# A third place for the even chunks' splits, and a new order of work between a graph layer and a loop of 64 expert chunks

## The chip, the core and the metric

The kernel runs on one core of a Trainium2 chip. Its engines work side by side, each through its own program in order: TensorE (PE) with its weight loads (PEld), VectorE (DVE), ScalarE (ACT), GpSimd (POOL), and SyncE (SP), which here only issues transfers. They hand work to each other through counting semaphores. The metric is the time of one execution on the device in microseconds (us); lower is better.

## The reference, cut to what matters

```python
# x: (1354, 256), adj: (1354, 1354) of 0 and 1
def _L0_gnn_ref(x, adj, ...):
    mask = (adj > 0).astype(x.dtype)
    agg = mask @ x / jnp.maximum(deg, 1.0)
    combined = concat(x @ W_self + b_self, agg @ W_nb + b_nb)
    return relu(combined @ W_comb + b_comb)

def _L0_ffn_ref(x, positions, scales, value_weight, out_W, out_b):   # 128 experts, value_weight (128, 256, 256)
    distances = norm(x[:, :, None, :] - positions)
    interactions = scales / (distances + 0.1)
    attn = softmax(interactions, axis=-1)
    out = einsum('btn,btd,nde->bte', attn, x, value_weight)
    return out @ out_W.T + out_b

x = x + _L0_gnn_ref(_layernorm(x), adj, ...)
x = x + _L0_ffn_ref(_layernorm(x), ...)
```

## The kernel before, in words

The 1354 tokens stand in 11 tiles of 128 rows (tile 10 has 74). The 128 experts are taken two at a time, as 64 chunks of 128 x 1024 values. Each float32 product is made of three matmuls: both operands are split into a high part, which ACT writes by a copy into a rounded type, and a low part, which POOL writes by a subtraction (DVE does some in the first stage); the three are high by high, high by low, low by high.

Tiles 0 to 2 are plain: each chunk is multiplied with them directly (`plain_products`, lines 1228 to 1230). Tiles 3 to 10 form four sets of two tiles, and each set with a chunk is one 2 x 2 block product done with seven products instead of eight (`set_products`, lines 1247 to 1249); for that POOL and ACT make mixed blocks of the chunk (`mix_experts`, `high_mix`, `low_mix`) beside the raw ones (`high_raw`, `low_raw`), and mixed blocks of the tokens (`mix_tokens`, `high_mixed_tokens`, `low_tokens`). DVE multiplies the seven results by the attention weights and adds them into accumulators in four instructions per set (lines 969 and 970; `add_first` makes the first expert's two, `add_second` the second's). The blocks of even and odd sets lie at opposite ends of the PSUM memory and meet in one bank, so the seventh product of a set waits until DVE has done three quarters of the set before (`set_rear`), and the first product until DVE has finished the set before that one (`set_added`). ACT scales the plain results (line 720) and POOL adds them (line 418).

A chunk's splits have two places: `v_hi0` and `v_lo0` for even chunks, and for odd chunks the memory of the combined weights `w12` and of `y_lo`, which are free after the graph layer. A place can be written again when the last set of the chunk before has been multiplied. When a split is finished (`v_made`), SP issues the load of the chunk that comes two later into the raw buffer.

The order is written out by hand, per engine. The stage of interest lies between the graph layer's last aggregated tiles (s = 8, 9, 10 in the loops over `TILES`) and the loop over chunks. For each tile t it needs, in this chain: aggregation and residual (DVE), moments, deviation by a square root (ACT), normalising (ACT), turning (PE), copies into `xs` and `t_hi` (ACT, `turned_tokens`, lines 669 and 671), cross products with the positions (PE, `cross_products`), square and root of the distance (ACT, `distances`, lines 682 and 685), the interaction (DVE, `interactions`, lines 1005 to 1007), the exponential with its sum (ACT, `exponent`, line 707), the reciprocal of the sum (DVE, `invert_total`, line 999) and the scaled weights (ACT, `weights`, line 713). ACT needs one function table for square roots and another for exponentials (`ACT_TABLE_LOAD`). Beside it PE starts on chunks 0 and 1 with a ramp of eight sets in the order `RAMP` = (0,0), (1,0), (0,1), (1,1), (2,0), (3,0), (2,1), (3,1), each pair being (set, chunk); six plain products are laid between them. They are numbered from 0 here: set 3 of the ramp is (1,1), set 5 is (3,0). From chunk 2 on the loop repeats two chunks per pass. In a chunk of the loop each set is followed by one plain product or half of one.

Of the kernel before, what the change touches and what calls it, by code (L numbers as in the profile page):

```python
# [63 lines left out]
def gnn_ffn(nc, x, adj, W_self, b_self, W_nb, b_nb, W_comb, b_comb,  # L64
# [22 lines left out]
    with ctx:  # L87
# [72 lines left out]
        v_hi = [v_hi0[:], w12.rearrange("p s k (b n c) -> p (s k b) n c", n=PAIR, c=P)]  # L160
        v_lo = [v_lo0[:], flat(y_lo)[:, 0:16 * P].rearrange("p (b n c) -> p b n c", b=8, n=PAIR)]
# [196 lines left out]
        def _(pool):  # L358
# [44 lines left out]
            def low_raw(b, parts=1):  # L403
                for n in range(parts):
                    e = slice(n * PAIR // parts, (n + 1) * PAIR // parts)
                    nc.gpsimd.tensor_tensor(v_lo[b][:, 0:4, e].rearrange("p j n c -> p n j c"),  # L406
                                            v_raw[:, b, e].rearrange("p n (j c) -> p n j c", j=4),
                                            v_hi[b][:, 0:4, e].bitcast(F32).rearrange("p j n c -> p n j c"),
                                            ALU.subtract)

            def low_mix(b, parts=1):
                for n in range(parts):
                    at, hi = slice(n * 4 // parts, (n + 1) * 4 // parts), slice(4 + n * 4 // parts, 4 + (n + 1) * 4 // parts)
                    last = nc.gpsimd.tensor_tensor(v_lo[b][:, hi], v_mix[:, at], v_hi[b][:, hi].bitcast(F32), ALU.subtract)  # L414
                last.then_inc(v_made, 1)
# [36 lines left out]
            low_raw(0)  # L452
# [3 lines left out]
            low_mix(0)  # L456
            pool.wait_ge(rest_in, 16 * REST_LOADS)
            for s in range(TILES):
# [29 lines left out]
            for t in range(EARLY_RESIDUALS // 2):  # L488
                residual(t)
# [8 lines left out]
            low_raw(0)  # L498
            pool.wait_ge(v_hi_mix, 3)
            low_mix(0)  # L500
            for t in range(2):
# [3 lines left out]
            with nc.Fori(1, CHUNKS // 2 - 1, engines=[mybir.EngineType.Pool]) as i:  # L505
                for b in range(2):
# [16 lines left out]
                    low_raw(1 - b)  # L523
# [15 lines left out]
            low_raw(1)  # L539
# [41 lines left out]
        def _(act):  # L581
# [6 lines left out]
            def high_raw(b):  # L588
# [197 lines left out]
            for t in (0, 1, 2):  # L786
                weights(t)
# [631 lines left out]
```

## Time and profile before

| | us |
|---|---|
| median of 3 runs | 1020.13 (1019.84 to 1020.68) |
| the profiled execution, its own time | 1018.67 |
| span of the profiled execution | 1016.9 |
| PE busy | 1001.0 |
| DVE busy | 906.6 |
| POOL busy | 772.5 |
| ACT busy | 358.1 |

The span reaches from the first to the last recorded instruction; the time of the execution holds about 1.8 us more. Times in a timeline are counted from the start of the span. A group such as x4 lists several equal instructions in one row, and its duration is the time that they took together. Two instructions of one engine in a row often overlap a little in the record, so the distance between two starts is the better measure of what one costs its engine. The square bracket tells how long the engine sat idle before the instruction and who ended that.

### The profile page before, as it was taken

How to read it: one execution, taken by the hardware profiler on the slowest of the kernel's cores; microseconds unless marked ns; L12 is line 12 of the kernel's file. 1: busy time of each engine (PE TensorE's matmuls, PEld its weight loads, DVE VectorE, ACT ScalarE, POOL GpSimd, SP SyncE). 2: the span in 40 equal slices, each digit the busy share in tenths (PEclk: the TensorE clock that was granted, in tenths of full speed). 3: DMA queues.
4: the chain of work that ended last, by engine and by line, in shares of the span. 5: the costliest groups of instructions: out<-in, count | busy, mean ns of one | idle time of the engine just before them, and what ended most of it. 6: DMA issues, size and time to landing. Idle time of an engine off the chain costs nothing.

```text
span 1016.9 us, 20546 instructions
## 1 busy us (share of the span) xinstructions
PE 1001.0 (98%) x7200; PEld 936.6 (92%) x7200; DVE 906.6 (89%) x1271; ACT 358.1 (35%) x756; POOL 772.5 (76%) x672
## 2 busy tenths in 40 slices
PE   8998999999999999999999999999999999999997
PEld 7897899999999999999999999999999999999996
DVE  5888899999999999999999999999999999999996
ACT  3668433333233332333323333233332333323322
POOL 3447788777787777877778777787777877778764
PEclk9999999999999999999999999999999999999999
DMA  7420011111110111111111111110111111111001
GB/s 248 165 66 22 22 41 41 22 40 41 41 41 23 39 41 41 41 24 38 41 41 41 23 39 41 41 41 26 36 41 41 41 25 37 41 41 41 21 1 56
DMA packets 23573, 45.66 MB, mean 45 GB/s; under 512 B 1830, under 2 KB 5306, under 8 KB 23556
## 3 DMA queue, kind: packets, MB, share of 16 engines
q1 hardware_dynamic: 22980, 44.39, 14.6%
q10 hardware_dynamic: 576, 1.05, 0.4%
q8 instruction: 10, 0.16, 0.1%
q14 instruction: 7, 0.06, 0.0%
HBM read 44.05 MB, written 1.39 MB: 45 GB/s over the span
## 4 chain that ended last, share of the span: by engine, by line
PE 91%; DVE 5%; ACT 2%; DMA 1%; issue 1%; SPq 0%; DVEq 0%; ACTq 0%
PE ps L1248 20%; PE ps L1249 20%; PE ps L1247 20%; PE ps L1229 9%; PE ps L1230 9%; PE ps L1228 9%; DMA b_cols<-in_L_gnn_b_nb_dram 1%; DVE attn L1006 1%; PE ps L1385 1%; PE ps L1186 1%; DVE normed L970 1%; PE ps L1188 1%; PE ps L1187 1%; DVE mask L941 1%; ACT attn L707 0%
## 5 line engine op out<-in xcount | busy, mean ns | idle before, releaser
L970 DVE SCALAR_TENSOR_TENSOR skip<-ps,attn_cur,skip 128x640 f32<-128x640 f32 x496 | 404.3, 878 | 38.1 <-PE ps L1249 38.1
L970 DVE SCALAR_TENSOR_TENSOR normed<-ps,attn_cur,normed 128x640 f32<-128x640 f32 x496 | 399.0, 875 | 37.7 <-PE ps L1249 37.7
L720 ACT ACTIVATE adj_sb<-ps,attn_cur 128x256 f32<-128x256 f32 x374 | 157.3, 472 | 599.1 <-PE ps L1230 589.8
L418 POOL TENSOR_TENSOR early<-early,adj_sb 128x512 f32<-128x512 f32 x189 | 233.6, 1236 | 163.3 <-ACT adj_sb L720 163.3
L1247 PE MATMUL ps<-v_hi,t_hi 128*128 128x256 f32 x896 | 252.5, 282 | 3.0 <-ACT attn L682 2.8
L1248 PE MATMUL ps<-y_lo,t_hi 128*128 128x256 f32 x896 | 253.1, 282 | 0.0
L1247 PE MATMUL ps<-w,t_hi 128*128 128x256 f32 x896 | 250.5, 280 | 1.2 <-DVE normed L970 0.5
L1248 PE MATMUL ps<-v_lo,t_hi 128*128 128x256 f32 x896 | 251.5, 281 | 0.0
L1249 PE MATMUL ps<-v_hi,t_lo 128*128 128x256 f32 x896 | 251.5, 281 | 0.0
L1249 PE MATMUL ps<-w,t_lo 128*128 128x256 f32 x896 | 251.4, 281 | 0.0
L1247 PEld LDWEIGHTS ps<-v_hi,t_hi 128*128 128x128 f32 x896 | 168.7, 188 | 9.5 <-ACT attn L682 3.0
L1247 PEld LDWEIGHTS ps<-w,t_hi 128*128 128x128 f32 x896 | 169.9, 190 | 8.0 <-POOL y_lo L414 0.9
L1248 PEld LDWEIGHTS ps<-v_lo,t_hi 128*128 128x128 f32 x896 | 168.8, 188 | 5.8
L1248 PEld LDWEIGHTS ps<-y_lo,t_hi 128*128 128x128 f32 x896 | 168.7, 188 | 5.7
L1249 PEld LDWEIGHTS ps<-v_hi,t_lo 128*128 128x128 f32 x896 | 168.9, 188 | 0.0
L1249 PEld LDWEIGHTS ps<-w,t_lo 128*128 128x128 f32 x896 | 168.5, 188 | 0.0
L406 POOL TENSOR_TENSOR y_lo<-v_raw,w 128x1024 fp32r<-128x1024 f32 x32 | 78.4, 2451 | 1.6 <-issue 1.6
L414 POOL TENSOR_TENSOR v_lo<-v_mix,v_hi 128x1024 fp32r<-128x1024 f32 x32 | 77.0, 2407 | 3.3 <-ACT v_hi L593 3.3
L406 POOL TENSOR_TENSOR v_lo<-v_raw,v_hi 128x1024 fp32r<-128x1024 f32 x32 | 77.0, 2405 | 3.3 <-ACT v_hi L589 3.3
L414 POOL TENSOR_TENSOR y_lo<-v_mix,w 128x1024 fp32r<-128x1024 f32 x32 | 78.8, 2462 | 0.0
L1230 PE MATMUL ps<-v_hi,t_lo 128*128 128x512 f32 x192 | 76.0, 396 | 0.0
L1229 PE MATMUL ps<-v_lo,t_hi 128*128 128x512 f32 x192 | 76.0, 396 | 0.0
(160 smaller groups left out, 1369.5 us busy)
## 6 DMA issues: line engine op xcount, KB each, us to landing
v_raw<-_L_ffn_value_weight_dram SPq DMA_DIRECT2D x64, 512.0 KB, 3.7
adj_sb<-in_adj_dram SPq DMA_DIRECT2D x10, 677.0 KB, 5.4
x_sb<-in_x_dram SPq DMA_DIRECT2D x2, 512.0 KB, 7.2
out_dram<-b_rep SPq DMA_DIRECT2D x6, 128.0 KB, 1.8
early<-in_L_gnn_W_comb_dram ACTq DMA_DIRECT2D x2, 256.0 KB, 7.3
adj_sb<-in_adj_dram SPq DMA_DIRECT2D x1, 391.4 KB
early<-in_L_gnn_W_self_dram ACTq DMA_DIRECT2D x1, 256.0 KB, 4.3
early<-in_L_gnn_W_nb_dram ACTq DMA_DIRECT2D x1, 256.0 KB, 5.8
```

The source lines that it names most:

```text
L406: nc.gpsimd.tensor_tensor(v_lo[b][:, 0:4, e].rearrange("p j n c -> p n j c"), v_raw[:, b, e].rearrange("p n (j c) -> p n j c", j=4), v_hi[ ...
L414: last = nc.gpsimd.tensor_tensor(v_lo[b][:, hi], v_mix[:, at], v_hi[b][:, hi].bitcast(F32), ALU.subtract)
L418: return nc.gpsimd.tensor_tensor(plain_acc[:, t], plain_acc[:, t], scaled[t], ALU.add)
L720: last = nc.scalar.activation(to[:, e].rearrange("p (j c) -> p j c", j=2), src[:, e], ACT.Copy, scale=cols(e))
L941: nc.vector.tensor_scalar(mask[0:r, i % 2, 0:T], adj_sb[0:r, i % ADJ_RING, :], 0.0, None, ALU.is_gt)\
L970: return nc.vector.scalar_tensor_tensor(a, five_at(q, h, e, r), scalar(r, t, e), a, ALU.mult, ALU.add)
L1228: nc.tensor.matmul(dst, hi, vh, start=(k == 0), stop=False)
L1229: nc.tensor.matmul(dst, hi, vl, start=False, stop=False)
L1230: last = nc.tensor.matmul(dst, lo, vh, start=False, stop=(k == K - 1))
L1247: nc.tensor.matmul(dst, hi, vh, start=True, stop=False)
L1248: nc.tensor.matmul(dst, hi, vl, start=False, stop=False)
L1249: last = nc.tensor.matmul(dst, lo, vh, start=False, stop=True)
```

## The change

It gives chunk 2's and all later even chunks' splits a third place (the memory of `y_hi` for the high parts and of `maskT` for the low ones, both free once the graph layer is done); chunk 0 alone keeps `v_hi0` and `v_lo0`. It parts `distances` into `squares` and `roots`, and puts the squares of tiles 8 and 9 among the exponentials. It moves the copies of turned tile 9 ahead of the exponentials of tiles 5 and 6, and those of tiles 1 and 2 behind the distances of tile 10. On POOL the whole low split of chunk 1 comes before tile 10's work, the last set's low tokens come behind chunk 2's mix, and the eight early residuals behind chunk 2's split. On DVE the interaction of tile 7 moves behind set 1 of the ramp, those of tiles 9 and 10 behind set 2, and set 3 ahead of the last two inversions. On PE tile 10 is turned after three products of set 2, and the plain products are spread so that the last set has one, too. In full but for renamed arguments:

```diff
+        v_hi = [flat(y_hi)[:, 0:16 * P]..., w12.rearrange(...), v_hi0[:]]
+        v_lo = [maskT.rearrange("p s j c -> p (s j c)")[:, 0:16 * P]..., flat(y_lo)[:, 0:16 * P]..., v_lo0[:]]
+        CHUNK_0 = 2
 # POOL
                 if s == 9:
                     pool.wait_ge(agg, TILES)
-                    pool.wait_ge(inter, 8)
+                    pool.wait_ge(inter, 7)
                     pool.wait_ge(v_hi_raw, 2)
-                    low_raw(1)
-                if s == LAST:
+                    low_raw(1, 1)
                     pool.wait_ge(v_hi_mix, 2)
                     low_mix(1)
...
             mix_tokens(SETS - 1)
             pool.wait_ge(inter, TILES)
-            for t in range(EARLY_RESIDUALS // 2):
-                residual(t)
-            low_tokens(SETS - 1)
             pool.wait_ge(v_in[0], 32)
             mix_experts(2)
-            for t in range(EARLY_RESIDUALS // 2, EARLY_RESIDUALS):
-                residual(t)
+            low_tokens(SETS - 1)
             pool.wait_ge(v_hi_raw, 3)
-            low_raw(0)
+            low_raw(0, 0)
             pool.wait_ge(v_hi_mix, 3)
             low_mix(0)
+            for t in range(EARLY_RESIDUALS):
+                residual(t)
 # ACT
                     for t in (3, 4):
                         exponent(t)
+                    turned_tokens(9)
                     negate(5, 7)
-                    for t in (5, 6, 0):
-                        exponent(t)
-                    turned_tokens(9)
-                    exponent(1)
                     for t in (3, 4):
                         weights(t)
-                    exponent(2)
+                    squares(8)
+                    for t in (5, 6):
+                        exponent(t)
+                    squares(9)
+                    exponent(0)
+                    for t in (5, 6):
+                        weights(t)
                 else:
                     deviation()
-                    for t in (5, 6):
-                        weights(t)
-                    distances(8)
+                    roots(8)
+                    weights(0)
                     norm()
 
-            distances(9)
-            for t in (0, 1, 2):
-                weights(t)
+            roots(9)
             turned_tokens(LAST)
             high_mixed_tokens(SETS - 2)
             distances(10)
+            first_plain(0)
+            for t in (1, 2):
+                exponent(t)
             exponents(7, 9)
-            first_plain(0)
-            exponents(9, 10)
-            exponents(10, 11)
-            for t in (7, 8):
+            for t in (1, 2):
                 weights(t)
             first_plain(1)
             high_mixed_tokens(SETS - 1)
+            for t in (7, 8):
+                weights(t)
+            exponents(9, 10)
+            exponents(10, 11)
+            first_plain(2)
             for t in (9, 10):
                 weights(t)
-            first_plain(2)
+            act.wait_ge(v_in[0], 32)
+            act.wait_ge(agg, TILES)
+            high_raw(0, 0)
+            act.wait_ge(v_mixed, 3)
+            high_mix(0)
...
-            act.wait_ge(v_in[0], 32)
-            act.wait_ge(set_done, RAMP.index((3, 0)) + 1)
-            high_raw(0)
-            act.wait_ge(v_mixed, 3)
-            high_mix(0)
 # DVE
-                if s in (8, LAST):
+                if s == 8:
                     interactions(s - 3)
                 if s == LAST:
-                    for t in (3, 4, 5, 6, 0, 1):
+                    for t in (3, 4):
                         invert_total(t)
 
                     dve.wait_ge(set_done, 2)
                     dve.wait_ge(attn_made, 2)
                     add_first(0, 0, ramp_weights(0), True)
-                    invert_total(2)
+                    for t in (5, 6):
+                        invert_total(t)
+                    add_second(0, 0, ramp_weights(0))
+                    invert_total(0)
...
-            add_second(0, 0, ramp_weights(0))
             dve.wait_ge(second_done, 1)
             ramp_set(1)
-            for t in range(8, TILES):
+            for t in (7, 8):
                 interactions(t)
-            for t in (7, 8):
+            ramp_set(2)
+            for t in (1, 2, 7, 8):
                 invert_total(t)
-            ramp_set(2)
+            for t in (9, 10):
+                interactions(t)
+            ramp_set(3)
             for t in (9, 10):
                 invert_total(t)
-            for n in range(3, 8):
+            for n in range(4, 8):
                 ramp_set(n)
 # PE
             set_products(1, CHUNK_0, None, (0, 1, 2, 3, 6))
             cross_products(9)
             pe.wait_ge(dist2, LAST - 1)
             set_products(1, CHUNK_0, None, (4, 5)).then_inc(second_done, 1)
-            turn_tile(LAST)
             pe.wait_ge(v_made, 2)
             set_products(0, 1, 2, range(0, 3))
+            turn_tile(LAST)
+            set_products(0, 1, 2, range(3, 6))
             cross_products(LAST)
-            set_products(0, 1, 2, range(3, 6))
             pe.wait_ge(dist2, TILES)
             plain_products(0, CHUNK_0)
             set_products(0, 1, 2, range(6, 7))
 
             ramp_set(3, 1, 0)
-            pe.wait_ge(plain_scaled, 2)
-            plain_products(2, 0)
+            ramp_set(4, 2, 0)
             for t in range(PLAIN):
-                ramp_set(4 + t, t, 1)
-            ramp_set(7)
+                ramp_set(5 + t, t, 1)
```

## Rows read from the trace of the kernel before

**Rows 1.** The page: part 1, and part 4 by engine

```profile
PE 1001.0 (98%) x7200; PEld 936.6 (92%) x7200; DVE 906.6 (89%) x1271; ACT 358.1 (35%) x756; POOL 772.5 (76%) x672
...
PE 91%; DVE 5%; ACT 2%; DMA 1%; issue 1%; SPq 0%; DVEq 0%; ACTq 0%
```

**Rows 2.** Busy us (and starts x) per engine by stretch, then clock, DMA

```profile
75.00:100.00 25.00, 20.20 (x151) 18.45 (x151) 21.91 (x59) 20.73 (x60) 18.26 (x24) 0.93 0.08 22
250.00:500.00 250.00, 250.00 (x1807) 235.57 (x1806) 228.52 (x285) 81.60 (x162) 199.97 (x158) 1.00 0.13 36
```

**Rows 3.** Timeline of PE: start, duration, instruction, [idle before, and who ended it]

```profile
90.07 0.33 PE L1201 MATMUL ps<-pos_norm,shares 64*128 64x128 f32 x1 [1.04 <-ACT t_hi L671]
...
93.87 0.38 PE L1247 MATMUL ps<-v_hi,t_hi 128*128 128x256 f32 x1 [2.83 <-ACT attn L682]
...
111.31 0.28 PE L1247 MATMUL ps<-v_hi,t_hi 128*128 128x256 f32 x1
...
115.18 0.28 PE L1247 MATMUL ps<-v_hi,t_hi 128*128 128x256 f32 x1
...
122.19 0.38 PE L1247 MATMUL ps<-w,t_hi 128*128 128x256 f32 x1 [0.51 <-DVE normed L970]
...
125.44 0.39 PE L1247 MATMUL ps<-v_hi,t_hi 128*128 128x256 f32 x1
```

**Rows 4.** Busy time of single microseconds; PEclk is the granted clock

```profile
94.00:95.00 1.00, 1.00 (x6) 0.99 (x6) 0.95 (x2) 0.97 (x4) 1.00 (x1) 0.59 0.00 0
...
97.00:98.00 1.00, 1.00 (x8) 0.95 (x6) 1.00 (x3) 0.52 (x2) 0.92 (x2) 0.71 0.69 53
```

**Rows 5.** Timeline of ACT

```profile
87.91 0.19 ACT L707 ACTIVATION_READ_ACCUMULATOR attn<-attn,neg_max 128x1 f32 x1
...
89.39 0.36 ACT L669 ACTIVATE early<-ps 128x256 f32<-128x256 f32 x1
...
91.39 1.28 ACT L734 ACT_TABLE_LOAD   x1
...
92.89 0.68 ACT L713 ACTIVATE attn<-attn,total 128x128 f32<-128x128 f32 x2
93.47 0.35 ACT L682 ACTIVATE attn<-ps,z_norm 128x128 f32<-128x128 f32 x1
```

**Rows 6.** Timeline of DVE

```profile
87.92 0.19 DVE L1005 TENSOR_SCALAR attn<-attn 128x128 f32<-128x128 f32 x1
...
91.08 1.68 DVE L969 TENSOR_SCALAR skip<-ps,attn 128x640 f32<-128x640 f32 x2 [0.48 <-ACT attn L713]
...
95.33 1.68 DVE L969 TENSOR_SCALAR skip<-ps,attn 128x640 f32<-128x640 f32 x2 [0.38 <-PE ps L1249]
...
98.50 0.63 DVE L1005 TENSOR_SCALAR attn<-attn 128x128 f32<-128x128 f32 x1
...
100.38 0.95 DVE L1006 RECIPROCAL attn<-attn 128x128 f32<-128x128 f32 x1
...
101.58 0.94 DVE L1006 RECIPROCAL attn<-attn 74x128 f32<-74x128 f32 x1
...
106.31 3.24 DVE L970 SCALAR_TENSOR_TENSOR skip<-ps,attn,skip 128x640 f32<-128x640 f32 x4
```

**Rows 7.** Timeline of POOL

```profile
93.77 2.38 POOL L414 TENSOR_TENSOR y_lo<-v_mix,w 128x1024 fp32r<-128x1024 f32 x1
...
97.78 1.28 POOL L435 TENSOR_TENSOR t_lo<-early,t_hi 128x512 fp32r<-128x512 f32 x1
...
102.93 2.83 POOL L446 TENSOR_TENSOR x_sb<-x_sb,b_out_bc 128x256 f32<-128x256 f32 x4 [1.62 <-DVE peak L1007]
106.80 1.30 POOL L435 TENSOR_TENSOR t_lo<-early,t_hi 128x512 fp32r<-128x512 f32 x1 [1.04 <-ACT t_hi L675]
108.05 0.76 POOL L398 TENSOR_TENSOR v_mix<-v_raw 128x256 f32<-128x256 f32 x1
...
111.09 2.83 POOL L446 TENSOR_TENSOR x_sb<-x_sb,b_out_bc 128x256 f32<-128x256 f32 x4
```

More of the change, by code:

```diff
@@ L401, in mix_experts, with low_raw, low_mix @@
                 nc.gpsimd.tensor_tensor(v_mix[:, 3], v_mix[:, 1], raw_block(b, B21), ALU.subtract).then_inc(v_mixed, 1)
[L403 to L415, printed above, removed]
+            def low_raw(b, to):
+                nc.gpsimd.tensor_tensor(v_lo[to][:, 0:4].rearrange("p j n c -> p n j c"),
+                                        v_raw[:, b].rearrange("p n (j c) -> p n j c", j=4),
+                                        v_hi[to][:, 0:4].bitcast(F32).rearrange("p j n c -> p n j c"), ALU.subtract)
+            def low_mix(to):
+                nc.gpsimd.tensor_tensor(v_lo[to][:, 4:8], v_mix[:], v_hi[to][:, 4:8].bitcast(F32), ALU.subtract)\
+                  .then_inc(v_made, 1)
             def add_plain(t):
@@ L451, in _ @@
             pool.wait_ge(v_hi_raw, 1)
-            low_raw(0)
+            low_raw(0, CHUNK_0)
             pool.wait_ge(pos_hi_made, 1)
@@ L455, in _ @@
             pool.wait_ge(v_hi_mix, 1)
-            low_mix(0)
+            low_mix(CHUNK_0)
             pool.wait_ge(rest_in, 16 * REST_LOADS)
@@ L538, in _ @@
             pool.wait_ge(v_hi_raw, c + 2)
-            low_raw(1)
+            low_raw(1, 1)
             pool.wait_ge(v_hi_mix, c + 2)
@@ L585, in deviations, with high_raw, high_mix @@
                 nc.scalar.activation(std[:, groups[g]], mv[:, groups[g], 1], ACT.Sqrt, bias=eps[:]).then_inc(std1, 1)
-            def high_raw(b):
-                nc.scalar.activation(v_hi[b][:, 0:4].rearrange("p j n c -> p n j c"),
+            def high_raw(b, to):
+                nc.scalar.activation(v_hi[to][:, 0:4].rearrange("p j n c -> p n j c"),
                                      v_raw[:, b].rearrange("p n (j c) -> p n j c", j=4), ACT.Copy).then_inc(v_hi_raw, 1)
-            def high_mix(b):
-                nc.scalar.activation(v_hi[b][:, 4:8], v_mix[:], ACT.Copy).then_inc(v_hi_mix, 1)
+            def high_mix(to):
+                nc.scalar.activation(v_hi[to][:, 4:8], v_mix[:], ACT.Copy).then_inc(v_hi_mix, 1)
             act.dma_start(w_self, W_self.rearrange("(p k) o -> p k o", k=K)).then_inc(w_self_in, 16)
@@ L655, in _ @@
                     act.wait_ge(v_in[0], 16)
-                    high_raw(0)
+                    high_raw(0, CHUNK_0)
                 if t == 11:
                     act.wait_ge(v_mixed, 1)
-                    high_mix(0)
+                    high_mix(CHUNK_0)
             def turned_tokens(t):
@@ L683, in distances, with roots @@
                                      bias=z_norm[0:r, t:t + 1]).then_inc(dist2, 1)
+            def roots(t):
+                r = rows(t)
                 act.wait_ge(dist2, t + 1)
@@ L691, in distances @@
                     root.then_inc(dist, 1)
+            def distances(t):
+                squares(t)
+                roots(t)
             def negate(a, b):
@@ L753, in _ @@
                         act.wait_ge(proj, TILES)
-                        high_raw(1)
+                        high_raw(1, 1)
                     norm()
@@ L849, in _ @@
                     act.wait_ge(set_done, c * SETS)
-                    high_raw(1)
+                    high_raw(1, 1)
                     act.wait_ge(v_mixed, c + 2)
@@ L1260, in first_set @@
                 pe.wait_ge(weights_act, 7)
-                set_products(0, 0, None, range(0, 4))
+                set_products(0, CHUNK_0, None, range(0, 4))
                 pe.wait_ge(maskT_made, 2 * TILES)
-                set_products(0, 0, None, range(4, 7))
+                set_products(0, CHUNK_0, None, range(4, 7))
             pe.wait_ge(shares_made, 1)
@@ L1306, in _ @@
                     last.then_inc(weights_turned, 1)
+            split_at = (CHUNK_0, 1)
             def ramp_set(n, t=None, b=0):
@@ L1313, in ramp_set @@
                 pe.wait_ge(xT2_lo, tiles_of(q)[1] + 1)
-                set_products(q, c, n, range(0, 6))
+                set_products(q, split_at[c], n, range(0, 6))
                 if t is not None:
                     pe.wait_ge(plain_scaled, b * PLAIN + t)
-                    plain_products(t, b)
-                set_products(q, c, n, range(6, 7))
+                    plain_products(t, split_at[b])
+                set_products(q, split_at[c], n, range(6, 7))
             pe.wait_ge(v_made, 1)
```

21 lines of the change are left out of this document (10 added, 11 removed).

## The prediction

> **What bounds the kernel now.** I read the page first. TensorE (PE) is busy 98% of the span and carries 91% of the chain that ended last [rows 1]. Then the busy time by stretch: in the long loop over chunks PE shows no idle time at all (250.00 of 250.00 us), while between 75 and 100 us it is idle for 4.8 of 25 us [rows 2]. So the change, which edits the stage between the graph part and the loop, can only matter by when that stage hands over. PE's timeline names the holes: 1.04 us waiting for ScalarE (ACT) to copy turned tile 9, 2.83 us waiting for the square of tile 8, and near the end 0.51 us for VectorE (DVE) [rows 3]; a short one waits for chunk 1's low split, which POOL ends at 96.15 [rows 7]. After the two large holes PE's granted clock fell to the lower of its two levels (1.2 of 2.4 GHz) from about 94.0 to 97.4 us: the mean is 0.59 in the first of those microseconds and 0.71 in the last, so it changed within both [rows 4]. From the seventh product of the first loop set on (125.44 us) PE never waits. My measure is therefore one number: by how much that point moves. Removing every hole and the slow clock would be worth some 6 us (4.4 for the three holes by name, and half of the 3.4 us of slow clock): an outer bound.
>
> **ACT, the early part.** Nothing is edited ahead of the exponential of tile 4, whose accumulator read starts at 87.91; the next ACT instruction issues at 88.00. New order: two copies of tile 9 (0.53, from the 89.39 copy to the 89.92 that follows them), one negation (0.22), the weights of tiles 3 and 4 (two issue in 0.58), then the square of tile 8 [rows 5]. 88.00 + 0.53 + 0.22 + 0.58 = 89.33; the second weight ends some 0.1 later. So DVE's first accumulation starts near 89.5 instead of 91.08, and PE finds tile 9 copied at 88.6, before its products end at 88.9: the 1.04 hole goes. The square of tile 8 ends near 89.7, while PE is at the cross product of tile 9 until 89.6: the 2.83 hole goes too. What is late next is chunk 1's low split and the first sums: POOL runs its two passes back to back from 88.0 (2.36 + 2.38, 0.04 overlapped) and ends at 92.7 instead of 96.15 [rows 7], DVE ends set 0 at 92.9. PE is idle from 90.6 to 93.0, a hole of 2.4 us in place of 3.9.
>
> The price of a square among exponentials no row shows, since all eleven stand among square roots. Its issue costs 0.27 to 0.38 by the neighbours [rows 5], or, were its table not loaded, two table loads of 1.28 each time. I take 0.28, as copies and scalings mixed with exponentials load nothing. The Trainium skill (ScalarE: Activation LUTs, "Table sets: the hidden batching unit") says that cheap functions such as relu stand in every set; by that rule the low end holds.
>
> **DVE, which I take to be the new bound.** Two accumulations 1.59, two inversions 0.13, two more accumulations 1.58: 92.8, then an inversion. The deviation of tile 10 comes later than before, as weights 5 and 6 wait for the inversions at 91.3: the table load starts at 92.0 instead of 91.39 [rows 5], so rstd is ready at 93.6 and set 1 starts at 93.87, against 95.33 before [rows 6]: 1.46 us gained. Set 1 takes 3.17 and ends at 97.04. Now interactions 7 and 8 follow; tile 7 stood at 87.9 before, where DVE otherwise waited. Undisturbed one takes 1.4 (1.2 from tile 9 to tile 10, whose additions ACT makes, and 0.2 for the addition); at 98.50 it took 1.88, because its addition (0.19 alone, 0.63 there) lasted until the POOL instruction of 97.78 ended [rows 6, 7]. In the new order the same POOL instruction, the low split of the third set's mixed tokens, starts near 96.6 to 97.0, just ahead of tile 7's addition at 97.04. I take 2.2 for tile 7 and 1.7 for tile 8, together 3.9 (2.9 if never held, 4.2 if held twice): set 2 starts at 100.9 (99.9 to 101.2). The Trainium skill (SBUF — State Buffer, "SBUF: two separate sides") states that DVE and GpSimd share one port pair under a lock held for a whole instruction; the trace agrees, 0.63 against 0.19, and the rule speaks against this change, as it puts tile 7 beside that instruction.
>
> Set 2 takes 3.18, four inversions 0.3, interactions 9 and 10 each 1.2 [rows 6]: 100.9 + 5.88 = 106.8. So interactions end 3.9 us later than now (102.85), and set 3 starts at 106.8 against 106.31. Against the whole change, DVE is no further at set 3 than it was: the 1.46 us go to tile 7's interaction (1.4) and to POOL.
>
> **POOL.** The wait for all eleven interactions stays ahead of chunk 2's mix, and the low split of the last set's mixed tokens now stands behind that mix. Before, POOL passed this wait at 102.93 and made that split at 106.80; now 106.8 + 0.16 + 3.04 (mix, 108.05 to 111.09) + 1.30 = 111.3 [rows 7]. PE's set 5 (last quarter of the tokens, chunk 0) waits for it.
>
> **PE.** It finishes set 4's first six products and the last plain product of chunk 0 near 107.7, waits for DVE's third quarter of set 3 (106.8 + 2.42 = 109.2), does the seventh, and waits again until 111.35: about 3.1 us idle between 107.7 and 111.35. From there three sets with one plain product each, 3.87 apiece (111.31 to 115.18 between equal products [rows 3]): 122.95, about where the loop begins now (122.99). The last ramp set is no longer bare, so its 0.51 hole goes, but the first loop set is bare as before and its seventh product waits for DVE: 0.27 + 2.42 + 0.04 after 122.95 = 125.7, against 125.44. **Sum: +0.2 us.** Bounds: set 2 at 99.9 gives 125.44 − 0.8; another 0.4 for tile 10's deviation not being late gives −1.2; held twice and 0.4 late at the top of the chain gives +0.9.
>
> **The third place.** Chunk 2's split no longer waits for set (3, 0): its high part moves from 116.1 to about 110.7, its low part ends near 116.5 instead of 122.0. PE wants it at 123, and there it waited for DVE, not for the split: worth nothing now, and if it had to be late it has 6 us of cover. Eight residual additions (5.7 us) move behind it, so POOL enters its loop near 124.4 against 124.26; chunk 3's split then has some 3.5 us before PE asks. The two weight loads that SP issues on finished splits go out about 3.4 and 5.5 us earlier; nobody waits for them. The loop keeps its instructions; only the address of one of two places changes, and PE, on its own bound there, reads the two existing places without idle time [rows 2].
>
> **Own time.** The profiled execution took 1018.67 us around a span of 1016.9; the median is 1020.13, 1.46 above. Nothing outside the span is edited, so +0.2 goes onto the median: 1020.3.
>
> **The rivals.**
> 1. *The clock falls again* (slower side). Two holes totalling 3.9 us with a few matmuls between cost the clock at 94 [rows 3, 4]; the new pair, 1.5 and 1.65 us about one group of three products, comes close. Some 3.4 us at the lower level lose half: 1.7, all of it handed on because PE has nothing to catch up with: 1022.0 (1021.6 to 1022.6). It decides when set 3 starts on DVE later than about 106, so that the two holes nearly join. For it: the likeness. Against it: the holes are shorter. The skill's TensorE: Matmul & The Clock Gate ("HAM oscillation — how this bites in real kernels") also has idle gaps throttling the clock. Chance 0.27.
> 2. *DVE is not held by POOL* and the wait shrinks: 1019.2 (1018.5 to 1019.6). The addition of tile 7 itself took 0.19 where POOL stood idle. Chance 0.15.
> 3. *The whole early gain is handed on*, because POOL's tokens or DVE's set 3 are not what PE waits for: the 2.4 us that the early holes still save, 1017.7. Against it stands the program order of POOL. Chance 0.05.
> 4. *The square is not in the exponential's table*: four more loads of 1.28 on ACT ahead of tile 10's deviation put 5 us onto DVE's set 1: 1025. Chance 0.04.
>
> **How the numbers follow.** The forecast has 0.49, with its own range 1019.5 to 1021.2. A measurement of this kernel tells 0.2% (2.0 us) from no change: faster means under 1018.1, slower over 1022.2. Faster: rival 3 and a sliver of 2, 0.06. Slower: half of rival 1 and rival 4 with a little of the forecast, 0.20. The rest, 0.74, is within. The range 1018.7 to 1022.6 leaves out rivals 3 and 4 and the edges of 1 and 2, under 0.2.
>
> **What would show it.** Right: DVE's first accumulation at 89.5; set 1 at 93.9; interaction 7 with an addition of over 0.6; the last interaction at 106.8; POOL's last token split ending at 111.3 with PE idle behind it; the first loop set near 123. The PE clock between 111 and 115 settles rival 1. Wrong: PE passing set 5 before 110, or a table load between the square of tile 8 and the weights of tile 6.

## The result

| | before | changed |
|---|---|---|
| median of 20 runs, us | 1019.94 | 1022.03 |
| the profiled execution, us | 1018.67 | 1019.50 |
| its span, us | 1016.9 | 1017.7 |
| start of ACT's exponential of tile 3 | 87.21 | 86.01 |
| seventh product of the first loop set | 125.44 | 126.14 |
| the same, counted from that exponential | +38.23 | +40.13 |

The changed kernel is slower: ratio 1.0021, with a 95% interval of 1.0015 to 1.0027, or 2.1 us. One run of the changed kernel took over 3 ms and is left out of the comparison. Its profiled execution is the shortest of its runs, in part because its first transfers landed earlier (the loads of x after 6.1 us at the median instead of 7.2): all that stands before the change ran 1.2 us ahead of the trace of before. So the two traces are laid on each other at the exponential of tile 3 on ACT, which stands just ahead of the first edit on ACT, and a time with a plus sign counts from there. Laid so, the loop begins 1.90 us later than before, and behind that point both traces need the same (891.5 and 891.6 us to the end of the span).

ACT in the trace of after (start, duration, instruction), to be held against [rows 5]:

```profile
86.80 0.36 ACT L664 ACTIVATE early<-ps 128x256 f32<-128x256 f32 x1
...
88.15 0.35 ACT L677 ACTIVATE attn<-ps,z_norm 128x128 f32<-128x128 f32 x1
88.40 0.39 ACT L709 ACTIVATE attn<-attn,neg_max 128x128 f32<-128x128 f32 x1
...
89.18 0.35 ACT L677 ACTIVATE attn<-ps,z_norm 128x128 f32<-128x128 f32 x1
...
90.83 1.28 ACT L736 ACT_TABLE_LOAD   x1
92.13 0.29 ACT L736 ACTIVATE std<-mv,eps 74x1 f32<-74x1 f32 x1
```

The copy of tile 9 comes directly behind tile 4's exponential, and the squares of tiles 8 and 9 (line 677) stand between exponentials with no table load beside them: 0.24 to 0.25 us from the start of one to the next exponential. The first load is the one at 90.83, for the deviation.

DVE in the trace of after, the counterpart of [rows 6]:

```profile
88.34 1.68 DVE L975 TENSOR_SCALAR skip<-ps,attn 128x640 f32<-128x640 f32 x2 [1.25 <-ACT attn L715]
...
92.76 1.68 DVE L975 TENSOR_SCALAR skip<-ps,attn 128x640 f32<-128x640 f32 x2
...
95.94 0.88 DVE L1011 TENSOR_SCALAR attn<-attn 128x128 f32<-128x128 f32 x1
...
98.06 0.48 DVE L1011 TENSOR_SCALAR attn<-attn 128x128 f32<-128x128 f32 x1
...
99.78 3.25 DVE L976 SCALAR_TENSOR_TENSOR skip<-ps,attn,skip 128x640 f32<-128x640 f32 x4
...
105.58 3.25 DVE L976 SCALAR_TENSOR_TENSOR skip<-ps,attn,skip 128x640 f32<-128x640 f32 x4
```

The first accumulation starts at +2.33 (before +3.87) and set 1 at +6.75 (before +8.12). Then tile 7's addition takes 0.88 and tile 8's 0.48, set 2 starts at +13.77, and set 3 at +19.57, where it started at +19.10 before. POOL, the counterpart of [rows 7]:

```profile
89.11 2.40 POOL L413 TENSOR_TENSOR y_lo<-v_mix,w 128x1024 fp32r<-128x1024 f32 x1
...
95.47 1.27 POOL L434 TENSOR_TENSOR t_lo<-early,t_hi 128x512 fp32r<-128x512 f32 x1
...
105.74 0.74 POOL L402 TENSOR_TENSOR v_mix<-v_raw 128x256 f32<-128x256 f32 x1 [6.75 <-DVE peak L1013]
...
108.74 1.26 POOL L434 TENSOR_TENSOR t_lo<-early,t_hi 128x512 fp32r<-128x512 f32 x1
```

The low split of the third set's mixed tokens runs from 95.47 to 96.74, over the start of tile 7's addition. Then POOL waits 6.75 us for the last interaction, mixes chunk 2, and ends the last set's token split at 110.00 (+23.99). And PE, against [rows 3], and below it stretches of one microsecond, against [rows 4] (busy share of PE, PEld, DVE, ACT and POOL, then the granted clock):

```profile
91.87 0.36 PE L1258 MATMUL ps<-w,t_hi 128*128 128x256 f32 x1 [2.33 <-DVE skip L976]
...
108.09 0.39 PE L1258 MATMUL ps<-v_hi,t_hi 128*128 128x256 f32 x1 [1.14 <-DVE skip L976]
...
110.11 0.36 PE L1258 MATMUL ps<-v_hi,t_hi 128*128 128x256 f32 x1 [1.40 <-POOL t_lo L434]
...
126.14 0.38 PE L1258 MATMUL ps<-y_hi,t_hi 128*128 128x256 f32 x1 [0.50 <-DVE normed L976]
```

```profile
111.00:112.00 1.00, 1.00 (x8) 1.00 (x7) 1.00 (x2) 0.53 (x1) 1.00 (x1) 0.56 0.00 0
...
113.00:114.00 1.00, 1.00 (x5) 0.90 (x4) 0.00 (x0) 0.00 (x0) 1.00 (x2) 0.50 0.00 0
114.00:115.00 1.00, 1.00 (x4) 0.74 (x4) 0.00 (x0) 0.00 (x0) 1.00 (x1) 0.73 0.00 0
115.00:116.00 1.00, 1.00 (x9) 0.94 (x8) 0.13 (x1) 0.56 (x2) 1.00 (x2) 1.00 0.00 0
```

The two early holes are one of 2.33 us, and the clock stays up behind it. But two new ones stand at 108.09 (1.14, for DVE's set 3) and 110.11 (1.40, for POOL's split). At 111.1 the granted clock falls to the lower level (0.50, or 1.2 GHz), for 3.4 us: a microsecond with a mean of 0.56 has spent about an eighth of itself at 1.00 and the rest at 0.50. Set 5 with its plain product and seventh takes 5.48 us (110.11 to 115.59) instead of 3.87: 1.61 us lost.

### The profile page after: what moved, and what is told of

Its sections match the earlier page's. It is cut to its first block, busy times and chain, and to the rows that moved or that the text cites. A ratio compares the mean times of both kernels' runs of the same rounds, so it can differ in the third digit from the quotient of the medians.

```text
span 1017.7 us, 20546 instructions
## 1 busy us (share of the span) xinstructions
PE 1000.6 (98%) x7200; PEld 936.8 (92%) x7200; DVE 906.1 (89%) x1271; ACT 358.2 (35%) x756; POOL 770.7 (76%) x672
## 4 chain that ended last, share of the span: by engine, by line
PE 92%; DVE 5%; ACT 1%; DMA 1%; issue 1%; POOL 0%; ACTq 0%; DVEq 0%
PE ps L1259 20%; PE ps L1260 20%; PE ps L1258 20%; PE ps L1240 9%; PE ps L1239 9%; PE ps L1241 9%; DVE attn L1012 1%; PE ps L1396 1%; DMA early<-in_L_gnn_W_comb_dram 1%; PE ps L1197 1%; PE ps L1199 1%; PE ps L1198 1%; DVE mask L947 1%; DVE skip L976 0%; PE ps L1289 0%
## 5 line engine op out<-in xcount | busy, mean ns | idle before, releaser
L1258 PE MATMUL ps<-y_hi,t_hi 128*128 128x256 f32 x868 | 244.0, 281 | 0.5 <-DVE normed L976 0.5
L1260 PE MATMUL ps<-y_hi,t_lo 128*128 128x256 f32 x868 | 244.4, 282 | 0.0
L1259 PE MATMUL ps<-maskT,t_hi 128*128 128x256 f32 x868 | 244.4, 282 | 0.0
L1258 PEld LDWEIGHTS ps<-y_hi,t_hi 128*128 128x128 f32 x868 | 164.1, 189 | 6.3 <-DVE normed L976 0.7
L1259 PEld LDWEIGHTS ps<-maskT,t_hi 128*128 128x128 f32 x868 | 163.7, 189 | 5.3
L1260 PEld LDWEIGHTS ps<-y_hi,t_lo 128*128 128x128 f32 x868 | 164.0, 189 | 0.0
L1240 PE MATMUL ps<-y_lo,t_hi 128*128 128x512 f32 x192 | 76.2, 397 | 0.0
L1239 PE MATMUL ps<-w,t_hi 128*128 128x512 f32 x192 | 76.0, 396 | 0.0
L1241 PE MATMUL ps<-w,t_lo 128*128 128x512 f32 x192 | 75.8, 395 | 0.0
L408 POOL TENSOR_TENSOR maskT<-v_raw,y_hi 128x1024 fp32r<-128x1024 f32 x31 | 75.0, 2419 | 0.6 <-ACT y_hi L584 0.6
```

The costliest lines, as they stand in the source:

```text
L408: nc.gpsimd.tensor_tensor(v_lo[to][:, 0:4].rearrange("p j n c -> p n j c"), v_raw[:, b].rearrange("p n (j c) -> p n j c", j=4), v_hi[to][: ...
L1239: nc.tensor.matmul(dst, hi, vh, start=(k == 0), stop=False)
L1240: nc.tensor.matmul(dst, hi, vl, start=False, stop=False)
L1241: last = nc.tensor.matmul(dst, lo, vh, start=False, stop=(k == K - 1))
L1258: nc.tensor.matmul(dst, hi, vh, start=True, stop=False)
L1259: nc.tensor.matmul(dst, hi, vl, start=False, stop=False)
```

## The experiments

Most edit the changed kernel; one edits the kernel before, one fills a hole in a kernel of these runs, and one is the changed kernel again. Ratios are to the kernel before on the same chip; the granted clock of a whole run is its mean over the span. The runs were made on four chips. In each of their traces, that of the unedited changed kernel included, the loop takes 0.9 to 1.5 us more than in the two traces of the result (875.5 to 876.0 us against 874.5 and 874.6, from its first seventh product to PE's first wait behind it); why is not known. So traces are compared up to the start of the loop, and times with runs on the same chip.

### The last token split ahead of chunk 2's mix

```diff
             pool.wait_ge(inter, TILES)
+            low_tokens(SETS - 1)
             pool.wait_ge(v_in[0], 32)
             mix_experts(2)
-            low_tokens(SETS - 1)
```

> Only POOL's order differs from the changed kernel: the low split of the last set's mixed tokens stands ahead of chunk 2's mix, still behind the wait for all interactions. Times are counted from the start of ACT's exponential of tile 3 (87.21 in the trace of before, 86.01 in that of after). Theory A, POOL's mix holds up set 5 and the two idle holes around it cost the clock: the split ends at +21.0 instead of +24.0, set 5 starts when DVE has finished set 3, +22.9 instead of +24.1; the second hole shrinks from 1.40 to about 0.3 us, the granted clock stays at its upper level, and 1.2 + 1.6 us come back: ratio to before 0.9993. Theory B, the clock falls from the first hole alone: only 1.2 us come back, 1.0009. Theory C, the loss lies in the third place and the loop: 1.0021 as with the change, with set 5 earlier all the same.

Measured: ratio 0.9997 (0.9988 to 1.0006). PE's timeline of this kernel, whose exponential of tile 3 starts at 87.00:

```profile
109.09 0.39 PE L1258 MATMUL ps<-v_hi,t_hi 128*128 128x256 f32 x1 [1.14 <-DVE skip L976]
...
109.97 0.36 PE L1258 MATMUL ps<-v_hi,t_hi 128*128 128x256 f32 x1 [0.27 <-DVE skip L976]
...
124.45 0.39 PE L1258 MATMUL ps<-y_hi,t_hi 128*128 128x256 f32 x1 [0.50 <-DVE normed L976]
```

Set 5 starts at +22.97 as theory A had it; the second hole is 0.27, and the clock reads its upper level until PE's work is done. The loop's first seventh product starts at +37.45, 2.68 us ahead of the changed kernel. Not all of that reaches the end: in the loop's first chunk PE waits once more for ACT (0.24), and the loop takes 0.4 us more than in the later trace of the unedited changed kernel. And of eleven timed runs three had a mean clock of 1.000, the others 0.995 to 0.998, so that in most of them it still fell somewhere. POOL's order is a cause; C is out, and in this trace B's fall behind the first hole alone did not come.

### The hole at set 5 filled

```diff
             ramp_set(4, 2, 0)
+            pe.wait_ge(plain_scaled, 3)
+            for _ in range(5):
+                nc.tensor.matmul(plain_bank, t_hi[:, t_plain(2, 0)], v_hi[CHUNK_0][:, 0:2]..., start=True, stop=True)
```

> The changed kernel with five extra matmuls on PE between set 4 and set 5, once the plain result of tile 2 has been read; their result is overwritten by the next plain product. They take 5 x 0.235 = 1.2 us of a hole of 1.40, so no wait changes: set 5 starts at +24.1 after the exponential of tile 3, as in the changed kernel. Theory A, the clock falls because of the two holes: it stays up, set 5 takes 3.87 instead of 5.48 us, ratio to before 2.1 - 1.6 = 0.5 us, 1.0005. Theory C, the loss has nothing to do with the clock: 1.0021. If the five matmuls are too little work to keep the clock: the slow stretch stays and the time too.

Measured: ratio 1.0002 (0.9993 to 1.0011), nearer to A's 1.0005 than to C's 1.0021. In this trace (exponential at 86.54) the clock fell behind the early hole, from 94.4 on, and set 5 starts half a microsecond later than forecast; but at set 5 the clock stays up:

```profile
109.13 0.39 PE L1258 MATMUL ps<-v_hi,t_hi 128*128 128x256 f32 x1 [1.31 <-DVE skip L976]
...
111.19 0.36 PE L1258 MATMUL ps<-v_hi,t_hi 128*128 128x256 f32 x1 [0.27 <-issue]
```

```profile
113.00:114.00 1.00, 1.00 (x8) 0.91 (x7) 0.15 (x1) 0.00 (x0) 1.00 (x1) 1.00 0.00 0
```

Set 5 starts at +24.65 and takes 3.85 us to its end (111.19 to 115.04 with its seventh product) instead of 5.48. The work was more, and the edit's own wait, for a scaling that ACT ends before, held nobody; what differs at set 5 is the clock.

### Interactions of tiles 9 and 10 behind set 3

```diff
+            ramp_set(3)
             for t in (9, 10):
                 interactions(t)
-            ramp_set(3)
```

> The changed kernel with DVE's interactions of tiles 9 and 10 behind set 3 of the ramp instead of ahead of it; POOL still waits for them before chunk 2's mix and the last token split. Theory A, POOL's chain sets set 5: the interactions end 3.2 us later, so the split ends at about +27.2 and set 5 starts there although DVE has finished set 3 at +20.4; the hole in PE grows to over 5 us, with a slow clock behind it: +3.2 us against the changed kernel, ratio to before about 1.0052. Theory D, DVE's set 3 is what PE waits for: set 5 starts near +21, 3 us earlier, and the ratio falls to 0.998 or below.

Measured: ratio 1.0047 (1.0030 to 1.0064), near A's 1.0052. Exponential at 86.79; PE and POOL:

```profile
114.63 0.55 PE L1258 MATMUL ps<-v_hi,t_hi 128*128 128x256 f32 x1 [6.30 <-issue]
```

```profile
110.28 0.72 POOL L402 TENSOR_TENSOR v_mix<-v_raw 128x256 f32<-128x256 f32 x1 [10.62 <-DVE peak L1013]
...
113.26 1.26 POOL L434 TENSOR_TENSOR t_lo<-early,t_hi 128x512 fp32r<-128x512 f32 x1
```

DVE starts set 4 at 111.08, so it had long finished set 3; PE still waits until POOL has made the split at 114.52 (+27.73), and its granted clock is at the lower level from 111.8, within the hole, to 118.6. The profile names no releaser for PE's wait; the split's end, 0.11 us ahead of PE's start, does. D is out: with the changed kernel's order on POOL, an earlier set 3 buys nothing.

### POOL kept away from tiles 7 and 8

```diff
             low_turned(LAST)
+            pool.wait_ge(inter, 9)
             low_tokens(SETS - 2)
```

> The changed kernel with one wait more on POOL: the low split of the third set's mixed tokens begins only when DVE has made the interactions of tiles 7 and 8. Theory A, those two are held by POOL's instructions: their additions take 0.2 each instead of 0.88 and 0.48, set 2 starts on DVE at +12.8 instead of +13.8, and all behind it, set 5 too, moves up by 1.0: ratio to before 1.0011, as the holes and the slow clock stay. Theory E, the two additions are slow for another reason, or set 2 waits for PE anyway: nothing moves, 1.0021.

Measured: ratio 1.0010 (1.0001 to 1.0019), the number that A had; but the changed kernel itself has measured 1.0021 and, in a later run below, 1.0013, so the ratio alone tells little. The trace (exponential at 86.43) confirms the one half of A and not the other:

```profile
96.36 0.21 DVE L1012 TENSOR_SCALAR attn<-attn 128x128 f32<-128x128 f32 x1
...
97.81 0.22 DVE L1012 TENSOR_SCALAR attn<-attn 128x128 f32<-128x128 f32 x1
...
99.99 3.26 DVE L977 SCALAR_TENSOR_TENSOR skip<-ps,attn,skip 128x640 f32<-128x640 f32 x4 [0.64 <-PE ps L1261]
```

The two additions take 0.21 and 0.22, so they were held by POOL's instructions. But set 2 starts at +13.56, not +12.8: in this execution the clock fell behind the early hole, at 93.1, PE made set 2's products late, and DVE waited 0.64 us. Set 5 moves up by nothing, to +24.21. The next kernel, which has this wait too and kept its clock there, shows set 2 at +12.84: 0.93 us on DVE is the price of the clash, and this run doesn't show it handed on to the loop.

### All three orders

POOL: the wait for tiles 7 and 8 as above, the last token split (and three residuals) ahead of the wait for all interactions. DVE and ACT:

```diff
             ramp_set(2)
             for t in (1, 2, 7, 8):
                 invert_total(t)
+            ramp_set(3)
             for t in (9, 10):
                 interactions(t)
-            ramp_set(3)
+            dve.wait_ge(attn_made, 9)
+            add_first(2, 4, ramp_weights(0), True)
             for t in (9, 10):
                 invert_total(t)
+            add_second(2, 4, ramp_weights(0))
 ...
             first_plain(2)
+            high_raw(0, 0)          # ahead of exponents(9, 10) and (10, 11)
+            high_mix(0)             # behind the first scale_plain
```

> The changed kernel with what the runs so far point to: POOL makes the last token split ahead of the wait for all interactions, and the third set's one behind tiles 7 and 8; DVE makes set 3 ahead of the interactions of tiles 9 and 10, and inverts those two tiles' sums in the middle of set 4; ACT puts chunk 2's raw high part ahead of the last exponentials and its mixed one behind the first plain scaling; three residuals move ahead. Times count from ACT's exponential of tile 3. Theory A, DVE's order and POOL's wait were what kept the early gain from the loop: set 5 starts at +20.2 instead of +24.1, no hole of over 1 us follows the first one, the clock stays up from +12 on, and the seventh product of the first loop set starts at +35.9 instead of +40.1 (before: +38.2): ratio 0.9978. Theory F, DVE simply has too much to do before the loop, in whatever order: that product starts at +38 or later, ratio 1.000.

Measured: the trace is theory A's, the times are not. Its span is 1014.9 and its execution took 1016.68; set 2 starts on DVE at +12.84, and the loop's first seventh product at +36.05 (exponential at 86.14):

```profile
98.98 3.26 DVE L980 SCALAR_TENSOR_TENSOR skip<-ps,attn,skip 128x640 f32<-128x640 f32 x4
```

```profile
91.99 0.36 PE L1265 MATMUL ps<-w,t_hi 128*128 128x256 f32 x1 [2.33 <-DVE skip L980]
...
122.19 0.39 PE L1265 MATMUL ps<-y_hi,t_hi 128*128 128x256 f32 x1 [0.50 <-DVE normed L980]
```

But the ratio is 0.9990 (0.9981 to 0.9999): of eleven runs the three with a mean clock of 1.000 have a median of 1018.4, and the six at 0.995 to 0.997 one of 1021.0. The early hole, 2.33 us as in the changed kernel, is left, so the suspicion is that the runs part by whether the clock falls behind it. The kernel with that hole filled, below, tests this.

### The third place alone, in the kernel before

```diff
+        v_hi = [y_hi's memory, w12's, v_hi0]; v_lo = [maskT's, y_lo's, v_lo0]; CHUNK_0 = 2
-            act.wait_ge(set_done, RAMP.index((3, 0)) + 1)
+            act.wait_ge(agg, TILES)          # high_raw(0) and high_mix(0) directly behind first_plain(2)
```

> The kernel before with the third place alone: chunk 2's split goes to the memory of y_hi and maskT, on ACT and POOL as soon as chunk 2's mix is made instead of after set (3, 0); no other order changes. The prediction's step: nobody waited for that split, so nothing moves: ratio 1.0000, chunk 2's low split ending some 5 us earlier on POOL, and the loop's products at 0.28 us from either place. Theory C, the new memory or the earlier split slows the loop: 1.001 or more. Theory G, the earlier split lets chunk 3's follow earlier and the loop start sooner: 0.999 or less.

Measured: ratio 1.0003 (0.9994 to 1.0012): nothing beyond some 0.9 us either way, as the prediction had it. The split ends earlier, by only 1.2 us in this trace, since four residuals stand before it on POOL here and the mix starts 2.1 us later (110.19 instead of 108.05); the loop's products take the same from either place (groups of the loop by line: busy us, mean ns of one | idle before):

```profile
118.38 2.40 POOL L418 TENSOR_TENSOR maskT<-v_mix,y_hi 128x1024 fp32r<-128x1024 f32 x1
```

```profile
L1253 PE MATMUL ps<-maskT,t_hi 128*128 128x256 f32 x834 | 235.0, 282 | 0.0
...
L1252 PE MATMUL ps<-y_hi,t_hi 128*128 128x256 f32 x833 | 234.0, 281 | 0.0
L1253 PE MATMUL ps<-y_lo,t_hi 128*128 128x256 f32 x814 | 229.7, 282 | 0.0
...
L1252 PE MATMUL ps<-w,t_hi 128*128 128x256 f32 x814 | 226.9, 279 | 0.0
```

This trace shows something else. It does all up to 93 us as the kernel before does, yet the clock, which fell there for 3.4 us [rows 4], stays down from 92.3 to 102.5:

```profile
92.00:93.00 1.00, 0.00 (x0) 0.00 (x0) 0.82 (x2) 0.99 (x3) 0.00 (x0) 0.64 0.00 0
...
97.00:98.00 1.00, 1.00 (x7) 1.00 (x6) 1.00 (x3) 0.52 (x1) 0.93 (x2) 0.50 0.67 74
...
102.00:103.00 1.00, 1.00 (x5) 0.78 (x4) 0.97 (x2) 0.99 (x4) 0.00 (x0) 0.74 0.00 0
```

Behind it the seventh product of the first loop set starts at 127.58, or +40.37 (the exponential of tile 3 stands at 87.21 as before): 2.14 us later than in the trace of before. The eleven runs beside before's show no such loss from the third place, so this is, as far as one trace can tell, what the long fall costs beyond the short one.

### The three orders and the early hole filled

```diff
             set_products(1, CHUNK_0, None, (4, 5)).then_inc(second_done, 1)
+            pe.wait_ge(dist2, LAST)
+            for _ in range(8):
+                nc.tensor.matmul(plain_bank, t_hi[:, t_plain(2, 0)], v_hi[CHUNK_0][:, 0:2]..., start=True, stop=True)
```

> The reordered kernel of the run before (all three orders) with eight extra matmuls on PE between set 1 and set 2, in the hole of 2.33 us that follows them; their result is overwritten by a later product. They take 8 x 0.235 = 1.9 us, so set 2 starts no later. The reordered kernel's single profile showed the upper clock throughout and the loop 2.2 us early, yet its runs spread from 1016.7 to 1021.8. Theory H, the clock falls in that early hole in many of the runs, and there PE is slow while DVE waits for set 2: with the hole filled the runs close up near the profile, ratio about 0.9977. Theory I, the spread comes from the transfers at the start: it stays, and the ratio remains 0.999.

Measured: ratio 0.9977 (0.9968 to 0.9985), what theory H had named, and the fastest of all: 1018.24 against 1020.30 for before beside it. All eleven runs have a mean clock of 1.000, and they lie between 1016.96 and 1018.79, so I is out. The step from 0.9990 is between two chips, and the two intervals overlap a little; that the early fall made it is read from the clocks of the runs (three of eleven at 1.000 without the fill, eleven with it), as the one trace without the fill has no fall. The hole before set 2 is 0.16 us and set 2's first product starts no later than without the fill (+5.86):

```profile
92.19 0.36 PE L1265 MATMUL ps<-w,t_hi 128*128 128x256 f32 x1 [0.16 <-DVE skip L980]
...
122.41 0.39 PE L1265 MATMUL ps<-y_hi,t_hi 128*128 128x256 f32 x1 [0.50 <-DVE normed L980]
```

### The early hole alone filled, in the changed kernel

The same eight matmuls with their wait, nothing else.

> The changed kernel with the same eight matmuls in its early hole and nothing else; their result is overwritten too. Theory A, in the changed kernel DVE and POOL set the pace after set 2, and only the clock's fall at set 5 costs: set 5 starts at +24.1 with the slow stretch behind it, the ratio stays near 1.0019 (at most 0.3 us better). Theory H applied here: the early hole's clock is what made it slower; the ratio falls to 1.001 or less.

Measured: ratio 1.0008 (1.0000 to 1.0017), which by itself lies on H's side, though its interval reaches A's. The trace speaks for A: set 5 starts at +24.18 (exponential at 86.18), with the fall behind it, and the mean clock of the runs is 0.998 or 0.999, which fits one fall each (3.4 us at half level is 0.0017 of the span).

```profile
110.36 0.55 PE L1258 MATMUL ps<-v_hi,t_hi 128*128 128x256 f32 x1 [1.42 <-POOL t_lo L434]
```

```profile
110.00:111.00 1.00, 0.65 (x3) 0.68 (x4) 1.00 (x2) 1.00 (x2) 0.38 (x2) 0.50 0.00 0
...
113.00:114.00 1.00, 1.00 (x9) 1.00 (x8) 0.00 (x0) 0.00 (x0) 1.00 (x2) 0.81 0.00 0
```

The ratio is to a kernel before whose own times vary with its clock, so the next two were run beside each other.

### Both holes filled, and the changed kernel beside it

> The changed kernel with matmuls in both holes (eight behind set 1, five behind set 4), whose results are overwritten; no wait or order changes. The mean clock of each run should then read 1.000, as with the fill and the three orders. Theory A, set 5 still starts at +24.1, and the clock's fall there cost 1.6 us, the early fall at most 0.3: 1.6 to 1.9 us less than the changed kernel beside it on the same chip, and about 0.2 us above before's profile in the place of the first loop set. Theory H, the early fall costs the changed kernel some 1.3 us as well: 2.5 to 3 us less than the changed kernel, below before.

> The changed kernel itself, as the yardstick for the run beside it on this chip. Its ratio to before should again be 1.0021, with at least one fall of the clock in each run (mean clock of 0.998 or less).

Measured: both fills 1020.25 (ratio 0.9995, 0.9986 to 1.0004), the changed kernel 1021.98 (1.0013, 1.0004 to 1.0022): 1.73 us between them, within A's 1.6 to 1.9 and short of H's 2.5 to 3 (drawn again and again from these runs, the difference lies between 0.8 and 2.3). The mean clock is 1.000 or 0.999 in all runs with the fills, and 0.995 to 0.998 in all runs of the changed kernel, where at least one fall was expected. With the fills:

```profile
110.70 0.36 PE L1258 MATMUL ps<-v_hi,t_hi 128*128 128x256 f32 x1 [0.26 <-issue]
...
125.20 0.39 PE L1258 MATMUL ps<-y_hi,t_hi 128*128 128x256 f32 x1 [0.23 <-DVE normed L976]
```

Set 5 still starts at +24.18, and the loop's first seventh product at +38.68: 0.45 us later than in the trace of before, although that trace has the clock's early fall in it and this one has none. The changed kernel has the same median as in the result (1021.98 and 1022.03), and yet its ratio is 1.0013 here and 1.0021 there. What varies is the kernel before: beside these runs it has a median of 1020.3 in its eight runs with a mean clock of 0.997 and of 1021.6 in the twelve with 0.994.

The trace of the changed kernel run again (exponential at 86.75) has both falls, from 94.4 and from 111.4, 3.4 us each:

```profile
95.00:96.00 1.00, 1.00 (x6) 1.00 (x6) 1.00 (x3) 1.00 (x3) 0.30 (x1) 0.50 0.60 231
...
112.00:113.00 1.00, 1.00 (x7) 1.00 (x6) 1.00 (x2) 0.77 (x1) 1.00 (x1) 0.50 0.00 0
```

With it, the four traces of the same kernel with either hole filled or not give the price of each fall. The rows are the seventh product of the first loop set, from three traces: with no fill, with the early one alone, and with the one at set 5 alone (exponential at 86.54); the one with both stands above.

```profile
127.36 0.39 PE L1258 MATMUL ps<-y_hi,t_hi 128*128 128x256 f32 x1 [0.50 <-DVE normed L976]
```

```profile
126.20 0.39 PE L1258 MATMUL ps<-y_hi,t_hi 128*128 128x256 f32 x1 [0.50 <-DVE normed L976]
```

```profile
125.68 0.39 PE L1258 MATMUL ps<-y_hi,t_hi 128*128 128x256 f32 x1 [0.50 <-DVE normed L976]
```

| first seventh product of the loop | fall at set 5 | hole at set 5 filled, no fall there |
|---|---|---|
| early fall | +40.61 | +39.14 |
| early hole filled, no fall there | +40.02 | +38.68 |

So the fall at set 5 costs 1.34 to 1.47 us at the start of the loop and the early one 0.46 to 0.59: more than A's 0.3, and well under H's 1.3. The trace in the result, which has the hole but not the early fall, fits with +40.13.

## Why the prediction was right and where it was wrong

The direction and the range held: a little slower was forecast, 1018.7 to 1022.6, and 1022.03 came. The likeliest case did not: 1020.3 was named with 0.49, and what came is rival 1, the clock's fall at set 5, named with 0.27 and 1022.0. That its number is met to 0.03 us is luck: the early fall, which a later trace of this kernel has, was not in it, and the same two kernels measured 1.0021 and 1.0013.

- **The square among exponentials**: right, no load; 0.24 to 0.25 us against 0.28 taken.
- **The early holes**: right. First accumulation +2.33 (forecast +2.3), PE's hole 2.33 us (forecast 2.4), set 1 at +6.75 (forecast +6.66).
- **Interactions 7 and 8 held by POOL**: right. The additions took 0.88 and 0.48; set 2 started at +13.77 (forecast +13.7). Without the clash it is +12.84. Rival 2, that they are not held, is out. The Trainium skill (SBUF — State Buffer, "SBUF: two separate sides") has a DVE instruction that needs the shared port pair and a GpSimd instruction exclude each other for the whole of it; these runs agree, 0.88 and 0.48 beside POOL's instructions and 0.21 and 0.22 with POOL kept away. Which instruction is held varies: with both holes filled it is tile 7's addition (0.87) and its product with the scales (0.60 instead of 0.29), while tile 8's addition takes 0.22, and set 2 starts at +13.81 all the same.
- **DVE no further at set 3 than before**: right, +19.57 against +19.10 (forecast +19.6).
- **POOL's last split behind the mix**: right. It ends at +23.99 (forecast +24.1), and set 5 waits for it. Moving that one call brings set 5 to +22.97, moving DVE's interactions without it brings +27.84.
- **The third place worth nothing**: right within 0.9 us; alone it measures 1.0003 (0.9994 to 1.0012), and PE's products take 0.28 us from the new place, too.
- **The sum of waits, +0.2 us**: with the clock kept up by the fills the loop begins 0.45 us later than in the trace of before. The term came out small and inside its bounds (−1.2 to +0.9). But the trace of before carries an early fall which the fills take away, so the waits by themselves may cost more than these two traces show; no trace of before without a fall is on record.
- **The clock**: the step that failed. The forecast had no fall in its sum. The two holes and their length stood in the prediction (1.5 and 1.65 us forecast, 1.14 and 1.40 us idle recorded), and so did the price (1.7 forecast; 1.61 in set 5 of the trace, 1.34 to 1.47 of it left at the start of the loop). What was wrong is the weighing: "the holes are shorter" was taken as a reason against, though two holes with a few matmuls between were all that the trace of before had to show for its own fall. A second fall, behind the early hole of 2.33 us, was not weighed at all; where it came it cost 0.46 to 0.59 us. In all 30 compared runs of the changed kernel the mean clock is 0.998 or less. The fall of before was also read 0.2 us too early: with levels of 1.00 and 0.50, means of 0.59 and 0.71 put it at 94.2 to 97.6 instead of 94.0 to 97.4; its length, 3.4 us, is right.

So the 1.90 us by which the loop starts late in the traces part into 0.45 for the waits and 1.45 for the clock at set 5 (+38.23, +38.68, +40.13). Rivals 3 and 4 are out: set 5 does wait for POOL, and there is no second table load. What stays open is why the early hole is followed by a fall in some executions and not in others, why a fall lasts 3.4 us in one execution and 10.2 in another of the same instructions up to there, and so how much of the ratio to before is luck of the kernel before's own clock: 1.0013 and 1.0021 were measured for the same two kernels.

## What to carry to other kernels

Before an engine's wait is moved past other work, write down what else is queued behind that wait: here one call (the last token split) stood behind a wait for the last interaction, which the same change made 4.0 us later (+19.57 for +15.56), and moving that call alone brought the loop 2.68 us ahead in the trace. On TensorE count a hole twice, once for its length and once for the clock behind it, and look at holes that stand close together: two of 1.1 and 1.4 us cost some 1.4 us more than they lasted. Filling the second was enough to keep the clock up there; filling the first alone was not tried. Where a hole can't be closed, matmuls whose result is thrown away can keep the clock up: thirteen of them in the two holes of the changed kernel took 1.73 us off its median on the same chip.

## What the runs showed of the hardware that was not expected

The kernel before has a mean granted clock of 0.994 to 0.997 in every one of its runs beside the experiments, never 1.000. Beside the kernel with three orders and a fill, its times fall into three groups by that clock: a median of 1021.5 at 0.994, 1020.0 at 0.997 and 1019.2 at 0.996. So how much of the clock is lost matters, but not alone; where it is lost may, as the two falls of the changed kernel, 3.4 us each, cost different times. Much of what looked like scatter between runs was this. The kernel with three orders lay between 1016.68 and 1021.76; with its early hole filled, eleven runs lay between 1016.96 and 1018.79. With both holes of the changed kernel filled some 2.5 us are left (1019.52 to 1021.99), at a clock of 0.999 or 1.000, so the clock is not all of it.

And once the clock is down, matmuls alone did not bring it up at once: in the trace of the third place alone it stayed at the lower level for 10.2 us, from 92.3 to 102.5, although PE is busy in the whole of every microsecond from 97 on.
